# Second router in the stream: the choice moved to unit 6, the places to unit 5 of the next batch

**Profiler page.** One profiled execution on the slowest core, in us unless ns is written; L12 is line 12 of the kernel. 1 busy time (PEld: TensorE's weight loads), 2 busy tenths in 40 slices (PEclk: granted clock), 3 DMA queues, 4 the chain that ended last, 5 costly groups with the idle time before them and its releaser, 6 DMA issues. The chain is left out here.

```text
span 2877.1 us, 55305 instructions
## 1 busy us (share of the span) xinstructions
PE 2619.4 (91%) x15852; PEld 1792.2 (62%) x15853; DVE 1305.3 (45%) x4106; ACT 1108.2 (39%) x3293; POOL 1152.9 (40%) x1592
## 2 busy tenths in 40 slices
PE   7899988999999998999589999999899985999997
PEld 3364436777777766777466767667676753555564
DVE  5642111222222222222168888788887883333332
ACT  1120001111111111111177777777777781233332
POOL 1124711333323322323357667677676761111111
PEclk9989998999999999999789999999999997999999
DMA  6597617887877867777636255262542712445452
GB/s 239 206 408 323 253 71 213 235 229 226 254 220 219 246 197 217 228 212 201 185 93 155 68 129 131 69 145 85 137 124 70 176 44 108 137 139 177 153 185 78
DMA packets 206498, 502.20 MB, mean 175 GB/s; under 512 B 30784, under 2 KB 78016, under 8 KB 187888
## 3 DMA queue, kind: packets, MB, share of 16 engines
q1 hardware_dynamic: 166704, 403.69, 44.7%
q0 software_dynamic: 37312, 77.34, 11.6%
q10 hardware_dynamic: 2304, 19.01, 1.6%
HBM read 322.88 MB, written 180.45 MB: 175 GB/s over the span
## 5 line engine op out<-in xcount | busy, mean ns | idle before, releaser
L1280 POOL TENSOR_SCALAR q_prob<-q_prob,q_norm 128x256 f32<-128x256 f32 x1024 | 496.4, 502 | 301.3 <-DVE q_norm L1669 300.6
L797 POOL DMA_INDIRECT rows_added<-e_eo,e_back x98 | 152.2, 1553 | 695.0 <-DVE e_eo L899 356.0
L944 PE MATMUL e_pg<-e_xt,e_wgu 128*128 128x192 f32 (+3 forms) x1536 | 325.0, 355 | 29.8 <-DVE e_h L892 21.0
L351 PE MATMUL q_tps<-g_ident,q_prob 128*128 128x128 f32 x2048 | 287.8, 285 | 58.2 <-POOL q_prob L1280 52.7
L944 PEld LDWEIGHTS e_pg<-e_xt,e_wgu 128*128 128x128 f32 x1536 | 270.1, 192 | 76.2 <-issue 37.2
L1439 ACT ACTIVATE q_prob<-q_masked,q_ntop 128x256 f32<-128x256 f32 x512 | 256.3, 502 | 136.8 <-DVE q_ntop L1667 136.5
L351 PEld LDWEIGHTS q_tps<-g_ident,q_prob 128*128 128x128 f32 x2048 | 227.5, 144 | 124.9 <-POOL q_prob L1280 99.9
L1654 DVE CUSTOM_DVE_ANT_0 q_masked<-q_score,q_mask 128x256 f32<-128x256 f32 x512 | 196.1, 420 | 164.1 <-PE q_score L1890 131.3
L974 PE MATMUL e_po<-e_wd,e_h 128*128 128x512 f32 x588 | 263.6, 594 | 1.7 <-issue 1.5
L1439 ACT ACTIVATE q_prob<-q_score,q_ntop 128x256 f32<-128x256 f32 x512 | 232.2, 457 | 0.0
L2075 POOL DMA_INDIRECT out<-x_eo,x_token x45 | 70.1, 1557 | 376.7 <-DVE x_token L2138 252.3
(11 more groups left out here) (263 smaller groups left out, 4511.9 us busy)
## 6 DMA issues: line engine op xcount, KB each, us to landing
e_wgu<-in_w_gate_up SPq DMA_DIRECT2D x64, 1408.0 KB
expert_slots<-z_zero SPq DMA_DIRECT2D x32, 1160.0 KB
e_xs<-expert_slots SPq DMA_DIRECT2D x254, 145.0 KB, 6.1
e_wd<-in_w_down SPq DMA_DIRECT2D x128, 256.0 KB
q_ks<-split SPq DMA_DIRECT2D x128, 256.0 KB, 5.6
split<-q_high SPq DMA_DIRECT2D x80, 256.0 KB, 2.7
expert_slots<-z_zero ACTq DMA_DIRECT2D x16, 1160.0 KB
q_qs<-split SPq DMA_DIRECT2D x64, 256.0 KB, 8.2
```

What stands on the lines that cost most here:

```text
L351: mm = pe.transpose(psum[:, c * P:(c + 1) * P], src[:, c * P:(c + 1) * P], t.ident[:, :])
L797: pool.indirect_dma_start(out=d["y"], out_offset=bass.IndirectOffsetOnAxis(ap=back[p][:, s:s + 1], axis=0), in_=eo[p][:, s, :], in_offset= ...
L944: mm = pe.matmul(pg[q][:, 0:w], wgu[p][:, c, f:f + P], xt[p][:, c, 0:w], start=(c == 0), stop=(c == DC - 1))
L1280: pool.tensor_scalar(half, half, norm[(b * NU + u) % NN][:, k:k + 1], 1.0, ALU.mult, ALU.mult).then_inc(prob_ready, 1)
```

**Starting point.**

| | before |
|---|---|
| time, median of 3 runs (lowest, highest) | 2873.64 us (2870.28, 2874.88) |
| profiled execution: its time, its span | 2878.87 us, 2877.1 us |
| busy: TensorE, VectorE, ScalarE, GpSimd | 2619.4, 1305.3, 1108.2, 1152.9 us |
| mean granted clock of TensorE | 0.962 of full speed |
| VectorE's addition for the logits (L1550), 8 times | first at 1671.3 us, last at 2404.6 us |
| VectorE's addition for the counts (L1571), 8 times | first at 1679.3 us, last at 2408.1 us |

**Computes.**

```python
x = x + tanh(g_xattn[1]) * attention1(layernorm(x), mask, ctx)       # 32 heads of 16, two softmaxes per row
# attention1: w = softmax(q k^T / 4 + mask); a = tanh(gate) * softmax(q a_k^T / 4); (w v + a a_v) @ Wo
h = layernorm(x).reshape(-1, 512)
logits = h @ router_weight.T + router_bias                            # 2048 tokens, 8 experts
top_vals, top_idx = top_k(logits, 2)
top_w = softmax(top_vals, axis=-1)
scores = zeros_like(logits).at[arange(T)[:, None], top_idx].set(top_w)
# every expert: gate/up, clipped swiglu, down; out = sum over experts of scores * expert_out
x = x + tanh(g_ffn[1]) * out
```

**Patch.** The logits leave the bank by one addition in unit 0 (`take_logits`), and the choice follows in unit 6 of the same batch. The counts of a batch are made in unit 2 of the batch after that, leave the bank by one addition there (`take_counts`), and the places and weights follow in unit 5; the scatter is in units 6 to 9. The last batch counts and places batch b - 2 in its unit 14, with the scatter in units 15 to 18. A new semaphore, `logits_taken`, says that the bank is free of the logits.

```diff
@@ -1036,7 +1036,8 @@
     TAKE = FIRST_PART + 2
     WL = E1 + 8 - K1
     TURN, TURN_LAST = NU - 2, 18
-    ROUTE_STEPS = 19
+    PLACE, CHOOSE, COUNT_LAST = 5, 6, 14
+    ROUTE_STEPS = 18
     JOB_STEPS = 25
     with ExitStack() as ctx:
         ph = Phase(nc, ctx, "q_")
@@ -1111,6 +1112,7 @@
             "router_in after_ready after_rstd_ready rows_normal rows_turned rows_taken logit_done soft_asked")
         soft_ready, chosen_ready, counted, count_taken, rows_placed, route_step, rstd_step, tables_in = ph.sems(
             "soft_ready chosen_ready counted count_taken rows_placed route_step rstd_step tables_in")
+        logits_taken, = ph.sems("logits_taken")
         ot_copied, out_ready, x_added, dve_step, pool_step, dve_seen, pool_seen, sp_seen = ph.sems("ot_copied out_ready x_added dve_step pool_step dve_seen pool_seen sp_seen")
         block = ctx.enter_context(nc.Block())
 
@@ -1305,9 +1307,11 @@
                     normalise_unit(b, u)
                     if b and u == 14:
                         find_after_rstd(b - 1)
-                    if b >= 2 and 5 <= u < 5 + ST * K1:
-                        scatter(b - 2, u - 5)
+                    if b >= 3 and PLACE + 1 <= u < PLACE + 1 + ST * K1:
+                        scatter(b - 3, u - PLACE - 1)
                     if b == B - 1:
+                        if COUNT_LAST + 1 <= u < COUNT_LAST + 1 + ST * K1:
+                            scatter(b - 2, u - COUNT_LAST - 1)
                         if TURN_LAST + 4 <= u < TURN_LAST + 4 + ST * K1:
                             scatter(b - 1, u - TURN_LAST - 4)
                         continue
@@ -1442,7 +1446,7 @@
                         for r in range(NPART):
                             if i == TAKE + 2 * r + (3 if r in ROTATED else 2):
                                 take_high(b + 1, r)
-                    if b >= 2 and i == 1:
+                    if b >= 2 and i == CHOOSE + 1:
                         soften(b - 2)
                     if last and i == TURN_LAST + 3:
                         soften(b - 1)
@@ -1541,14 +1545,18 @@
                 dve.wait_ge(rows_turned, ST * b + s + 1)
                 dve.tensor_copy(xts[s], bank).then_inc(rows_taken, 1)
 
-            def choose(b, route):
+            def take_logits(b):
 
                 dve.wait_ge(logit_done, b + 1)
                 if b == 0:
                     dve.wait_ge(router_in, 16 * 4)
                 dve.sem_inc(dve_seen, 1)
-                route(dve.tensor_tensor(logit[:, :, 0:E1], out[:, 0:ST * E1].rearrange("p (s e) -> p s e", e=E1),
-                                        router_b[:, :].unsqueeze(1).to_broadcast([P, ST, E1]), ALU.add))
+                dve.tensor_tensor(logit[:, :, 0:E1], out[:, 0:ST * E1].rearrange("p (s e) -> p s e", e=E1),
+                                  router_b[:, :].unsqueeze(1).to_broadcast([P, ST, E1]), ALU.add).then_inc(logits_taken, 1)
+
+            def choose(b, route):
+
+                dve.wait_ge(logits_taken, b + 1)
                 for s in range(ST):
                     route.later(dve.max(best[:, s, :], logit[:, s, :]))
                 route.all()
@@ -1563,13 +1571,16 @@
                 route(dve.tensor_tensor(chosen_before[:, i + 1, :], chosen_before[:, i, :], chosen[:, 0, :], ALU.add))
                 dve.tensor_tensor(chosen_before[:, i + 2, :], chosen_before[:, i + 1, :], chosen[:, 1, :], ALU.add).then_inc(chosen_ready, 1)
 
-            def place_rows(b, route):
-
-                at = slice(ST * b, ST * b + ST)
+            def take_counts(b):
+
                 dve.wait_ge(counted, b + 1)
                 dve.sem_inc(dve_seen, 1)
                 dve.tensor_tensor(place[:, :, :], out[:, 0:ST * E1].rearrange("p (s e) -> p s e", e=E1),
                                   region[:, :].unsqueeze(1).to_broadcast([P, ST, E1]), ALU.add).then_inc(count_taken, 1)
+
+            def place_rows(b, route):
+
+                at = slice(ST * b, ST * b + ST)
                 dve.wait_ge(count_taken, b + 1)
                 route(dve.tensor_tensor(place[:, :, :], place[:, :, :], chosen[:, :, :], ALU.mult))
                 for s in range(ST):
@@ -1701,13 +1712,23 @@
                         take_rows(b - 1, i - turn, out[:, :])
                 if b >= 2:
                     if i == 0:
+                        take_logits(b - 2)
+                    if i == CHOOSE:
                         choose(b - 2, route)
+                if b >= 3:
                     if i == 2:
+                        take_counts(b - 3)
+                    if i == PLACE:
+                        place_rows(b - 3, route)
+                if last:
+                    if i == COUNT_LAST:
+                        take_counts(b - 2)
                         place_rows(b - 2, route)
-                if last:
                     if i == TURN_LAST + 2:
+                        take_logits(b - 1)
                         choose(b - 1, route)
                     if i == TURN_LAST + 4:
+                        take_counts(b - 1)
                         place_rows(b - 1, route)
 
             route = Serial(dve, route_step, 0, 2 + ROUTE_STEPS * B + JOB_STEPS)
@@ -1734,7 +1755,9 @@
                 normalise_rows(B - 1, s)
             for s in range(ST):
                 take_rows(B - 1, s, tps[:, s, :])
+            take_logits(B - 1)
             choose(B - 1, route)
+            take_counts(B - 1)
             place_rows(B - 1, route)
             lay_out_jobs(route)
             route.close()
@@ -1799,6 +1822,8 @@
 
             def count_rows(b):
                 pe.wait_ge(chosen_ready, b + 1)
+                if b + 3 < B:
+                    pe.wait_ge(logits_taken, b + 2)
                 count = out[:, 0:ST * E1]
                 pe.matmul(count, t.before[:, :], chosen[:, :, :].rearrange("p s e -> p (s e)"), start=True, stop=False)
                 mm = pe.matmul(count, t.ones[:, :], chosen_before[:, ST * b:ST * b + ST, :].rearrange("p s e -> p (s e)"), start=False, stop=True)
@@ -1822,9 +1847,12 @@
                         if b == 2:
                             pe.wait_ge(router_in, 16 * 4)
                         row_logits(b - 2)
-                    if i == 2:
+                if b >= 3 and i == 2:
+                    count_rows(b - 3)
+                if last:
+                    if i == COUNT_LAST:
+                        pe.wait_ge(x_added, ST * b)
                         count_rows(b - 2)
-                if last:
                     if i == TURN_LAST + 2:
                         row_logits(b - 1)
                     if i == TURN_LAST + 4:
@@ -1835,8 +1863,10 @@
                 if i in (4, 5, 6, 7):
                     k, n = i // 2, i % 2
                     if n == 0:
-                        if b >= 2 and i == 4:
-                            pe.wait_ge(count_taken, b - 1)
+                        if b >= 3 and i == 4:
+                            pe.wait_ge(count_taken, b - 2)
+                        elif b == 2 and i == 4:
+                            pe.wait_ge(logits_taken, 1)
                         pe.wait_ge(v_ready, NVAL * b + k)
                     values(k, out, range(n * DC, (n + 1) * DC))
                 if i in (8, 9, 10, 11) and not first:
```

**After the run.** Run time stayed within half a per cent, down by 0.40%.

The changed kernel took 2865.53 us (median of 20 runs, 2853.55 to 2875.46) against 2876.70 us for the kernel before beside it (20 runs); the ratio is 0.9960 with a 95% interval of 0.9951 to 0.9969, about 11 us. The forecast was 21 us.

The account below looks back on a forecast made before the run. The prediction took VectorE to be busiest at each batch's start and TensorE to bound units with projection pieces. Gains of 15 (batches 2 to 6), 1.5 (last batch) and 5 us (clock) sum to about 21 us: 2852 us, range 2838 to 2866.

Parts of the forecast that it names:

- VectorE is the busiest engine in units 0 to 3, and 3.7 us come off it there: Batch start, second attention: VectorE busy 10.38 us of 12, TensorE 8.38; the change takes some 3.7 us off VectorE.
- Of this, 3 us a batch reach the end, 15 us in batches 2 to 6: Batch start: TensorE's own work then limits part of it, so 3 us counted per batch, 15 us in all.
- The moved work fits into VectorE's idle time around units 5 and 6: Units 5 and 6: VectorE's idle 2.65 and 1.86 us before the score arrived takes nearly all the moved work.
- what spills delays unit 7's masking by about a microsecond, and TensorE does not notice: Unit 7: spilled work delays its masking about a microsecond; scores are two units ahead, so TensorE should not notice.
- The clock gives back 5 us: Batch starts: denser work shortens some falls of TensorE's granted clock after it had waited; 5 us in all.
- the stretch that the forecast read: In two of six batches: granted clock 0.57 to 0.59 for 12 us after TensorE had waited.
- The last batch gains 1.5 us, with one more placement in its unit 14: Last batch: gains less than the others, about 1.5 us, because one placement is added at its unit 14.

**Why the gain was half of the forecast.**

The main cause of the 11 us: the start of a batch, units 0 to 4, went from 15.2 to 12.9 us on average in batches 2 to 6, because router work left VectorE there and TensorE got its softmax rows sooner. Of these 2.3 us a batch, 2.1 us lie in unit 2, which the placement left (5.6 us before, 3.5 us after). Both moves are needed. With the places alone put back into unit 2, that unit grew by 1.9 us again and the kernel took 2877.37 us, ratio 1.0005 to the kernel before; with the choice alone put back into unit 0 it took 2874.28 us, ratio 0.9991.

- *VectorE is the busiest engine in units 0 to 3, and 3.7 us come off it there.* Right: its busy time in units 0 to 4 of batch 4 fell from 13.6 to 10.6 us, and the gaps between the short router instructions went with them. *Of this, 3 us a batch reach the end, 15 us in batches 2 to 6.* This term was too large; it measured 11.7 us, 2.3 us a batch. The placement's part stayed. The choice's did not: with it gone, unit 2's masking came 6.54 us after unit 0's in batch 4, against 6.55 us before, and waited 1.69 us for TensorE, which limits these units once the choice is gone (eight more logit products, 0.9 us of TensorE, lengthened unit 0 of batch 4 by 0.9 us after the change and by 0.3 us before it) and which in each of batches 2 to 6 ran 3.4 us of them at the lower clock. Where the clock stayed at its full level, the same distance was 5.15 us (batch 7 of the changed kernel), and with the choice alone put back, also at the full clock, 6.56 us. So the choice was worth 1.4 us a batch, and the clock took it back.
- *The moved work fits into VectorE's idle time around units 5 and 6; what spills delays unit 7's masking by about a microsecond, and TensorE does not notice.* This is the step that failed. The delay was as forecast, 1.1 us, but the idle times that were to take the work, 2.65 and 1.86 us, lie ahead of the maskings of units 5 and 6; behind unit 6's masking, where the choice went, VectorE had only 0.86 us. And TensorE noticed 0.9 us of the delay in each of six batches, 5.2 us in all. The scores are indeed two units ahead; the chain that was overlooked goes through ScalarE: late masking, late exponentials of unit 7, and behind them in ScalarE's order the copy that frees the shared PSUM bank for TensorE's output piece in unit 8. With the choice one unit later, where VectorE had had 1.85 us of idle time, units 8 to 12 went from 15.65 to 14.6 us and the kernel took 2859.78 us, ratio 0.9943. The Trainium skill, "PSUM — Partial Sum Buffer", section "Engine vs sequencer instructions", says that ScalarE's queue is strictly first in, first out. The trace agrees: the copy starts at 1936.97 us, after four exponentials that started at 1934.97 us, though its values had been made by about 1934.5 us.
- *The clock gives back 5 us.* It gave 3.2 us in units 4 to 8 of batches 2 to 4, where the long stretches of batches 2 and 4 at the lower clock went away, and took 2.5 us in unit 13 of batches 3 and 4, where there had been none. Such stretches in unit 13 also appear in batch 1 of three of the other traces, which no edit touches, so they may not belong to the change; what decides where they fall is open. The forecast also left out that in the kernel before the clock fell for 3.4 us in units 0 and 1 of the other four batches too (in batch 6 it is 0.50 from 2154.6 to 2157.9 us, just ahead of the stretch that the forecast read). There it cost little: units 0 and 1 took 6.7 to 6.8 us instead of 6.55 us.
- *The last batch gains 1.5 us, with one more placement in its unit 14.* Right in size: 101.0 us became 99.6 us, with 2.1 us lost in unit 14 and 3.3 us gained in units 0 to 4, where the clock stayed at its full level.

Added up: 11.7 + 1.4 + 3.2 - 4.3 (units 8 to 12 of batches 2 to 6) - 2.5 = 9.5 us; with 1.6 us that batches 0 and 1 happened to be shorter, that is the stage's 11.1 us. Of the 1.6 us, 1.5 us are luck: in batch 1 the changed kernel's trace lacks a stretch of 3.4 us at the lower clock that the six other traces have there. That the sum equals the difference of the medians is in part chance as well, as one execution of each kernel was traced.

**What to carry to other kernels.**

Idle time of an engine is room for other work only if nobody waits for what comes after it: follow the delayed instruction through the next engine's order to every buffer that it frees, not only to its direct consumer. When the busiest engine of a stretch is relieved, ask what the second engine does there at the clock that it will have; part of the relief may only uncover it. Two moves that each bring next to nothing can bring a gain together, so an experiment that undoes one of them doesn't measure its share. Before a part is called worthless, compare stretches with the same granted clock.

**What was not expected of the hardware.**

VectorE's normalisation, 512 elements wide, took 0.54 us as a rule but 1.73 to 2.03 us in unit 8 of batches 3 to 6 of the changed kernel (in the kernel before once, 1.98 us). In the timeline of the changed kernel, batch 4:

```profile
1938.36 1.84 POOL L1282 TENSOR_SCALAR q_prob<-q_prob,q_norm 128x256 f32<-128x256 f32 x4
1938.76 1.73 DVE L1481 TENSOR_SCALAR q_straight<-g_xr,q_mv,q_rstd 128x512 f32<-128x512 f32 x1
```

It ends at 1940.49 us, 0.29 us after GpSimd's four divisions. With the places put back into unit 2, the normalisation in unit 8 of batch 3 took 0.60 us, and GpSimd's group took 2.04 us instead of 1.84. The Trainium skill, "SBUF — State Buffer", section "Who interferes with whom", says that VectorE in one of its two-port modes, which `tensor_scalar` can enter, contends with GpSimd for a shared pair of ports, and that whichever issues first holds the pair for its whole instruction while the other is blocked. The two rows fit this, though VectorE ended only behind all four divisions. It cost little here: units 8 to 12 took 15.52 us in batch 2 without it and 15.64 us in batch 3 with it.

The clock fell in batch 4 of the changed kernel although TensorE had been nearly always busy. Windows of that kernel, the 7 us before:

```profile
1905.00:1912.00 7.00, 6.69 (x79) 5.78 (x78) 6.54 (x27) 5.71 (x23) 4.20 (x9) 0.99 0.97 242
```

Its longest wait in them was 0.31 us, and 1.85 us of the busy time were the 16 small logit products. Then the granted clock was 0.50 from 1911.9 to 1915.2 us. With the choice in unit 7 the same work came in batch 4 and the clock stayed at its full level, with units 0 to 4 at 11.55 us, while batch 3 of that run had the fall and took 12.98 us.
